# Swapping two jobs between ScalarE and VectorE in the fourth layer of a four-layer convolution chain

## The chip, the cores and the metric

The kernel runs on one core of a Trainium2 chip. Its time is the device time of one launch in microseconds (us). The kernel before takes 10413.11 us, the median of three runs (10410.79 to 10427.35).

## The reference

The input `x` is a float32 tensor of 16 images, 32 channels, 256 x 256 pixels. Four layers follow each other, each of the form `x = x + layer(_gn(x))`, where `_gn` normalises each image over pairs of channels (16 groups). Layer 1 (tag `l0` in the kernel) is a tile-wise normalisation, a PReLU and a 3x3 convolution; layer 2 (`l1`) is a 3x3 convolution with bias; layer 3 is a fractional Fourier transform with a 1x1 mix; layer 4 is a 1x1 projection, a depthwise 3x3 convolution, a batch normalisation, a GELU, offsets and a bilinear sampling. The part of layer 4 that is changed is the projection with the depthwise convolution:

```
out = jnp.einsum('oi,bihw->bohw', proj_w[:, :, 0, 0], x) + proj_b[None, :, None, None]
h = jax.lax.conv_general_dilated(out, dw_w, window_strides=(1, 1), padding=((1, 1), (1, 1)), feature_group_count=C, ...)
h = h + dw_b[None, :, None, None]
mean = h.mean(axis=(0, 2, 3))
var = h.var(axis=(0, 2, 3))
```

The kernel fuses projection and depthwise convolution into one 3x3 convolution of 32 to 32 channels, writes `h` to DRAM and keeps the mean and variance of each image for the batch normalisation, which a later phase applies.

## The kernel before

The program is a sequence of phases: `x_stats`, `conv_phase` (layer 1), `conv16_phase` with tag `l1` (layer 2), `fourier_phase`, `conv16_phase` with tag `l3` (layer 4's convolution), `sample_phase`. Each phase is a block in which every engine has its own written-out instruction stream, and the streams meet only through semaphores. There is no scheduler and no planner: the order on each engine is the order of the code.

`conv16_phase` (L754) serves layers 2 and 4; `fused` is true for layer 4. Partitions hold 4 image rows times 32 channels. An image is cut into 8 strips, 128 strips in all. For each strip:

- SyncE loads a strip with one more row into `raw`, and stores the result `res` to DRAM.
- ScalarE's `normalise` (L884) writes the normalised strip twice: as float16 into `up[k][:, 0]` (the high part) and as float32 into `exact`.
- GpSimd's `low` (L938) writes `exact - high` as float16 into `up[k][:, 1]` (the low part, L943). It waits for `pad_ready` of the strip before, so it never runs beside the copies of `below`.
- VectorE's `below` (L1072) makes the second operand `down`: one copy of all of `up` (L1080), and then, for the 32 partitions at each end, a copy shifted by one row (L1084). Then it raises `pad_ready`.
- TensorE multiplies `up` and `down` by the high and low parts of the weights (L981, 72 matmuls of 512 columns per strip) into one half of PSUM.
- The result is evicted from PSUM with a scale and a bias, and VectorE's `finish` (L1087) corrects the two edge columns (L1093) and, in the first and last strip of an image, one row (L1099), and takes `bn_stats` of the strip (L1115). After the last strip of an image it aggregates these (L1127, L1130).

Layers 2 and 4 differ in who does what. In layer 2, ScalarE makes the shifted copies of the high part (`shift_hi`, L899), VectorE those of the low part only (`kinds` is the slice 1 to 2, so L1084 copies 32x2064), and VectorE evicts PSUM (L1107), adding `raw`. There is no edge correction. In layer 4 before, VectorE makes the shifted copies of both parts (L1084 copies 32x4128), and ScalarE evicts (L908 in `evict`).

The order inside one turn of the loops, for strip `s`: ScalarE does `normalise(s+3)` and then `shift_hi(s+2)` in layer 2, or `evict(s)` in layer 4 before. VectorE does `below(s+2)`, then `finish(s)`. GpSimd does `low(s)` in order. The semaphores that carry this are `up_done` (ScalarE to GpSimd), `lo_done` (GpSimd to VectorE and ScalarE), `whole` (VectorE's large copy is done), `pad_ready` (VectorE to TensorE and GpSimd), `shifted_hi` (ScalarE to TensorE), `tile_done` (TensorE to the evicting engine), `taken` (evicted) and `fixed` (corrected, to SyncE's store).

Of the kernel before, what the change touches and what calls it, by code (L numbers as in the profile page):

```python
# [34 lines left out]
ALU = mybir.AluOpType  # L35
ACT = mybir.ActivationFunctionType
# [8 lines left out]
STRIPS = G // GS  # L45
# [708 lines left out]
def conv16_phase(nc, B, t, keep, tag, src, dst, weights, bias_col):  # L754
# [3 lines left out]
    fused = tag == "l3"  # L758
# [8 lines left out]
    with ExitStack() as ctx:  # L767
        def sb(name, shape, dt=FP32):
            return ctx.enter_context(nc.sbuf_tensor(f"{tag}_{name}", shape, dt))
# [3 lines left out]
        size = sb("size", [P, 8])  # L773
# [6 lines left out]
        res = [sb(f"res{k}", [P, GS * W]) for k in range(2)]  # L780
# [12 lines left out]
        ps = ctx.enter_context(nc.psum_tensor(f"{tag}_ps", [P, 2, NT, 512], FP32))  # L793
# [5 lines left out]
        Z = B if fused else 0  # L799
        N0 = Z * STRIPS  # L800
# [74 lines left out]
        def inside(tile):  # L875

            return tile.rearrange("p (g w) -> p g w", w=PW)[:, :, 1:W + 1]

        @block.scalar
        def _(act):  # L880
            act.wait_ge(to_act, turn + 1)
            nc.scalar.activation(a[:, :], a[:, :], ACT.Sqrt).then_inc(from_act, 1)

            def normalise(b, s, n, u2):  # L884
                k = s % LB
                act.wait_ge(loaded[k], (b * 2 + (Z * 2 + s // LB + 1)) * 32)
                act.wait_ge(tile_done[k % 2], u2 + (Z * STRIPS + 3))
                act.wait_ge(lo_done, n + (N0 + 1))
                act.sem_inc(act_passed, 1)
                for out in (inside(up[k][:, 0, :]), exact[k % 2][:, :, :]):  # L890
                    nc.scalar.activation(out, raw[s % RB][:, :, :], ACT.Identity, bias=n_bias[:, bass.ds(b, 1)],  # L891
                                         scale=n_scale[:, bass.ds(b, 1)]).then_inc(up_done, 1)

            def shift_hi(s, n):

                k = s % LB
                act.wait_ge(whole, n + (N0 + 1))
                for part in (slice(0, C), slice(3 * C, P)):
                    ins = nc.scalar.activation(down[k][part, 0, :], up[k][part, 0, PW:PW + ROWS], ACT.Identity)  # L899
                ins.then_inc(shifted_hi, 1)  # L900

            def evict(b, s):
                h = s % 2
                act.wait_ge(stored[h], (b * (STRIPS // 2) + (Z * (STRIPS // 2) + s // 2)) * 16 + 1)
                act.wait_ge(stat_w, b * STRIPS + (N0 + s - 1))
                for j in range(2):
                    act.wait_ge(tile_done[h], b * STRIPS + (Z * STRIPS + s // 2 * 2 + 6 + j))
                    nc.scalar.activation(res[h][:, j * 1024:(j + 1) * 1024],  # L908
                                         ps[:, h, 2 * j:2 * j + 2, :].rearrange("p j n -> p (j n)"), ACT.Identity,
                                         bias=size[:, 6:7], scale=size[:, 4:5]).then_inc(taken[h], 1)  # L910

            def body(b, last):
                after = None if last else act.snap(b + 1)
                for s in range(STRIPS):
                    n, s3, later = ahead(b, s, 3)
                    if not (last and later):
                        normalise(after if later else b, s3, n, b * STRIPS + (s + 3) // 2 * 2)
                    n, s2, later = ahead(b, s, 2)
                    if not fused and not (last and later):
                        shift_hi(s2, n)  # L920
                    if fused:
                        evict(b, s)

            act.wait_ge(norm_ready, was_ready + 1)
            act.wait_ge(cleared, (was_ready + 1) * LB)
            for s in range(3):
                normalise(0, s, s, s // 2 * 2)
                if not fused and s < 2:
                    shift_hi(s, s)
            act.wait_ge(w_ready, was_ready + 1)  # L930
            strips(act, body)

        @block.gpsimd
# [16 lines left out]
        @block.tensor  # L950
        def _(pe):
            pe.wait_ge(to_group, 2 * turn + 1)
            nc.tensor.matmul(ps[:, 1, 0, 0:B], keep["gavg"][:, :], m0[:, :], start=True, stop=True).then_inc(from_group, 1)
            pe.wait_ge(to_group, 2 * turn + 2)
            nc.tensor.matmul(ps[:, 1, 1, 0:B], keep["gavg"][:, :], b2[:, :], start=True, stop=True).then_inc(from_group, 1)
            pe.wait_ge(to_pe, was_asked + 1)
            nc.tensor.matmul(ps[0:1, 0, 0, 0:P], size[:, 0:1], eye[:, :], start=True, stop=True).then_inc(from_pe, 1)
            pe.wait_ge(to_pe, was_asked + 2)
            nc.tensor.matmul(ps[:, 0, 1, 0:2], ones[:, :], size[0:1, 2:4], start=True, stop=True).then_inc(from_pe, 1)
            if fused:  # L960
                pe.wait_ge(to_pe, was_asked + 3)
                for j in range(2):
                    ins = nc.tensor.matmul(ps[:, 1, 2 + j, :], ind_wb[:, :],
                                           ind[:, 2 * j:2 * j + 2, :].rearrange("p g w -> p (g w)").bitcast(BF16),
                                           start=True, stop=True)
                ins.then_inc(from_pe, 1)
            pe.wait_ge(w_ready, was_ready + 1)

            def body(b, last):
                for s in range(STRIPS):  # L970
                    n, k, h = b * STRIPS + s, s % LB, s % 2
                    pe.wait_ge(pad_ready, n + (N0 + 2))
                    if not fused:
                        pe.wait_ge(shifted_hi, n + 1)
                    pe.wait_ge(taken[h], b * STRIPS + (Z * STRIPS + s // 2 * 2 + 1))
                    for j in range(NT):
                        for kx in range(3):
                            for wts, part in ((w_hi, 0), (w_lo, 0), (w_hi, 1)):
                                for half in range(2):
                                    two = (up, down)[half][k][:, part, 2 * j * PW:(2 * j + 2) * PW].rearrange("p (g w) -> p g w", w=PW)  # L980
                                    ins = nc.tensor.matmul(ps[half * HALF:(half + 1) * HALF, h, j, :],  # L981
                                                           wts[:, half, kx, :], two[:, :, kx:kx + W],
                                                           start=(kx == 0 and wts is w_hi and part == 0),
                                                           stop=(kx == 2 and part == 1))
                        if j % 2:
                            ins.then_inc(tile_done[h], 1)

            with pe.Fori(0, B) as b:
                body(b, False)

        @block.vector
        def _(dve):
# [79 lines left out]
            def below(b, s):  # L1072

                n, k = b * STRIPS + s, s % LB
                dve.wait_ge(lo_done, n + (N0 + 3))
                edge = {0: (slice(3 * C, P), slice(0, PW)), STRIPS - 1: (slice(0, C), slice(ROWS, ROWS + PW))}.get(s)
                if edge:
                    nc.vector.memset(up[k][edge[0], :, edge[1]], 0.0).then_inc(edge_done, 1)
                    dve.wait_ge(edge_done, b * 2 + (Z * 2 + (1 if s == 0 else 2)))
                nc.vector.tensor_copy(down[k][:, :, :], up[k][:, :, 0:ROWS]).then_inc(whole, 1)  # L1080
                dve.wait_ge(whole, n + (N0 + 1))
                kinds = slice(0 if fused else 1, 2)
                for part in (slice(0, C), slice(3 * C, P)):
                    ins = nc.vector.tensor_copy(down[k][part, kinds, :], up[k][part, kinds, PW:PW + ROWS])  # L1084
                ins.then_inc(pad_ready, 1)

            def finish(b, s):  # L1087
                n, h, u2 = b * STRIPS + s, s % 2, b * STRIPS + (Z * STRIPS + s // 2 * 2)
                if fused:
                    dve.wait_ge(taken[h], u2 + 3)  # L1090
                    grid = res[h][:, :].rearrange("p (g w) -> p g w", w=W)
                    ends = grid[:, :, 0:W:W - 1]
# [7 lines left out]
                    ins.then_inc(fixed, 1)  # L1100
                    dve.wait_ge(fixed, n + 1)
                else:
                    dve.wait_ge(stored[h], (b * (STRIPS // 2) + s // 2) * 16 + 1)
                    dve.wait_ge(old_loaded[s % LB], (b * 2 + (s // LB + 1)) * 16)
                    for j in range(2):
                        dve.wait_ge(tile_done[h], u2 + (6 + j))
# [27 lines left out]
            for s in range(2):  # L1134
                below(0, s)
# [947 lines left out]
```

## Time and profile before

The profiled execution took 10419.24 us, with a span of 10417.5 us from its first to its last instruction, at a mean granted TensorE clock of 0.967.

| | PE | DVE | ACT | POOL |
|---|---|---|---|---|
| busy, us | 9499.0 | 8649.9 | 7338.6 | 4780.8 |
| share of the span | 91% | 83% | 70% | 46% |

PE is TensorE, DVE is VectorE, ACT is ScalarE, POOL is GpSimd. The shares are means over phases of different kinds. The changed phase runs from about 7585 us (its first instruction) to 8740 us; the phase of layer 2, which uses the same functions, from about 1769 us to 2895 us. A line such as L943 is a line of the kernel before.

### The profile page before, as it was taken

Reading aid. Unit: us, or ns where it says so; the run is one execution under the profiler, and the core shown is the slowest. Engines: PE = TensorE matmul, PEld = TensorE weight load, DVE = VectorE, ACT = ScalarE, POOL = GpSimd, SP = SyncE. Lnnn points to the kernel's source line nnn. Section 1 sums busy time; section 2 is a strip of 40 time slices with the busy share of each in tenths; the row PEclk is TensorE's granted clock in tenths of the full one; section 3 lists DMA queues with packets and bytes.
Section 4 is the critical chain, followed back from the end, with each engine's and each line's share of the span. In section 5 each row is a group of like instructions: output and inputs, shape, how many; then the busy total and the mean of one; then the engine's idle time right before and its main releaser. Section 6 shows DMA issues by size and latency. Waiting matters only on the chain. (4 is left out here: it accounts for less than half of the span.)

```text
span 10417.5 us, 144897 instructions
## 1 busy us (share of the span) xinstructions
PE 9499.0 (91%) x48709; PEld 4162.8 (40%) x48710; DVE 8649.9 (83%) x8796; ACT 7338.6 (70%) x5585; POOL 4780.8 (46%) x1495
## 2 busy tenths in 40 slices
PE   0399997999989999999999999999679998999999
PEld 0133332555534444444444444444234443444443
DVE  8777777899957888888888888888677777999998
ACT  0377775999957777777777777777467776666666
POOL 3277776555522222222222222222045556999998
PEclk6699998999999999999999999999889999999999
DMA  9666665999934666666666666666688888999998
GB/s 368 244 230 226 230 231 183 278 296 297 293 95 146 205 216 201 214 207 208 214 203 216 202 212 210 207 216 202 226 239 255 255 255 268 326 330 327 327 330 283
DMA packets 780801, 2518.35 MB, mean 242 GB/s; under 512 B 68176, under 2 KB 464976, under 8 KB 596304
## 3 DMA queue, kind: packets, MB, share of 16 engines
q1 hardware_dynamic: 780752, 2517.75, 74.4%
q8 instruction: 24, 0.39, 0.0%
q14 instruction: 25, 0.20, 0.0%
HBM read 1575.86 MB, written 941.62 MB: 242 GB/s over the span
## 5 line engine op out<-in xcount | busy, mean ns | idle before, releaser
L1638 PE MATMUL ft_psb<-col_m,ft_zh 128*128 128x512 f16 x8192 | 2436.1, 379 | 0.0
L981 PE MATMUL l_ps<-l_up,l_w_hi 128*64 128x512 f16 x6144 | 1879.9, 381 | 167.1 <-DVE l_down L1084 93.6
L981 PE MATMUL l_ps<-l_down,l_w_hi 128*64 128x512 f16 x6144 | 1882.8, 382 | 0.0
L1696 POOL CAST ft_xh<-ft_raw 128x2048 f16<-128x2048 f32 x128 | 241.9, 1889 | 3470.7 <-DVE ft_raw L1793 3470.7
L943 POOL TENSOR_TENSOR l_up<-l_exact,l_up 128x2304 f16<-128x2304 f32 x256 | 1137.2, 4442 | 1074.1 <-DVE l_down L1084 790.7
L1638 PE MATMUL ft_psb<-col_m,ft_zl 128*128 128x512 f16 x4096 | 1552.4, 379 | 0.0
L635 PE MATMUL l_ps<-l_pad,l_wt 128*64 128x512 f32 x6144 | 1320.7, 593 | 37.7 <-POOL l_pad L536 37.7
L1627 PE MATMUL ft_psa<-row_m,ft_xh 128*128 128x512 f16 x4096 | 1222.8, 380 | 49.9 <-DVE ft_zl L1787 32.6
L1787 DVE SCALAR_TENSOR_TENSOR ft_zl<-ft_psa,ft_zh 128x1024 f16<-128x1024 f32 x512 | 624.3, 1219 | 688.2 <-ACT ft_zh L1708 688.2
L1638 PEld LDWEIGHTS ft_psb<-col_m,ft_zh 128*128 128x128 f16 x8192 | 801.4, 98 | 966.9 <-ACT ft_y L1715 0.8
L981 PE MATMUL l_ps<-l_down,l_w_lo 128*64 128x512 f16 x3072 | 1168.5, 380 | 0.0
L981 PE MATMUL l_ps<-l_up,l_w_lo 128*64 128x512 f16 x3072 | 1167.0, 380 | 0.0
L1715 ACT ACTIVATE ft_y<-ft_psb 128x1024 f32<-128x1024 f32 x512 | 523.1, 1022 | 877.8 <-PE ft_psb L1638 877.8
L1328 PE MATMUL sp_ps<-sp_h,sp_woff 128*128 128x512 f32 x2048 | 930.7, 603 | 88.0 <-ACT sp_one_diag L1276 64.3
L981 PEld LDWEIGHTS l_ps<-l_up,l_w_hi 128*64 128x64 f16 x6144 | 673.1, 110 | 806.7 <-issue 141.4
L1257 ACT ACTIVATE sp_ps<-sp_ps 128x1024 f32<-128x1024 f32 x512 | 517.0, 1010 | 419.7 <-PE sp_ps L1328 419.7
L635 PEld LDWEIGHTS l_ps<-l_pad,l_wt 128*64 128x64 f32 x6144 | 433.6, 136 | 924.1 <-issue 924.1
L891 ACT ACTIVATE l_up<-l_raw,l_n_bias,l_n_scale 128x2304 f16<-128x2304 f32 x256 | 592.9, 2316 | 282.8 <-POOL l_up L943 258.8
L552 POOL TENSOR_TENSOR l_y<-l_even,l_odd 128x2304 f32<-128x2304 f32 x128 | 649.6, 5075 | 306.8 <-ACT l_odd L572 306.8
L1627 PE MATMUL ft_psa<-row_m,ft_xl 128*128 128x512 f16 x2048 | 777.2, 379 | 0.0
L1698 POOL TENSOR_TENSOR ft_xl<-ft_raw,ft_xh 128x2048 f16<-128x2048 f32 x128 | 762.5, 5957 | 10.2
L981 PEld LDWEIGHTS l_ps<-l_down,l_w_hi 128*64 128x64 f16 x6144 | 674.5, 110 | 22.7
(294 smaller groups left out, 19958.1 us busy)
## 6 DMA issues: line engine op xcount, KB each, us to landing
x_dram<-l_res SPq DMA_DIRECT2D x256, 1024.0 KB, 4.8
ft_pair<-both_dram SPq DMA_DIRECT2D x256, 1024.0 KB, 7.9
l_raw<-x_dram SPq DMA_DIRECT2D x224, 864.0 KB, 8.1
l_raw<-in_xr SPq DMA_DIRECT2D x128, 1280.0 KB, 7.2
xs_raw<-in_xr SPq DMA_DIRECT2D x128, 1024.0 KB, 4.8
ft_raw<-x_dram SPq DMA_DIRECT2D x512, 256.0 KB, 8.1
both_dram<-ft_mg SPq DMA_DIRECT2D x512, 256.0 KB, 7.0
both_dram<-ft_an SPq DMA_DIRECT2D x512, 256.0 KB, 3.4
```

Of the source, the lines that this page charges most:

```text
L552: nc.gpsimd.tensor_tensor(act_out[h][:, in_tile(h), :], even[h][:, in_tile(h), :], odd[h][:, in_tile(h), :], ALU.add) \
L635: ins = nc.tensor.matmul(ps[half * HALF:(half + 1) * HALF, h, j, :], wt[:, half, kx, :], window(pad[h], half, j, kx), start=(kx == 0), sto ...
L891: nc.scalar.activation(out, raw[s % RB][:, :, :], ACT.Identity, bias=n_bias[:, bass.ds(b, 1)], scale=n_scale[:, bass.ds(b, 1)]).then_inc(u ...
L943: nc.gpsimd.tensor_tensor(inside(up[k][:, 1, :]), exact[k % 2][:, :, :], inside(up[k][:, 0, :]), ALU.subtract).then_inc(lo_done, 1)
L981: ins = nc.tensor.matmul(ps[half * HALF:(half + 1) * HALF, h, j, :], wts[:, half, kx, :], two[:, :, kx:kx + W], start=(kx == 0 and wts is ...
L1257: nc.scalar.activation(flat, flat, ACT.Tanh).then_inc(th_ready, by)
L1328: ins = nc.tensor.matmul(ps[:, half, axis, j, :], woff[:, axis, :], hb[k][:, at:at + 512], start=True, stop=True)
L1627: ins = nc.tensor.matmul(ps_a[:, SLOT[i], wc, :], x[k][:, hc, i, wc * P:(wc + 1) * P], row_m[:, part, hc, :, :].rearrange("p a w -> p (a w)"),
L1638: ins = nc.tensor.matmul(ps_b[:, i % 2, pc, :], z[i][:, wc, im * W + pc * P:im * W + (pc + 1) * P], col_m[:, half, wc, 1 - im:3 - im, :].r ...
L1698: nc.gpsimd.tensor_tensor(xl[k][:, :, :, :], raw[k][:, :, :, :], xh[k][:, :, :, :], ALU.subtract) \
L1715: nc.scalar.activation(whole(y[k][:, i, :, :]), whole(ps_b[:, i % 2, :, :]), ACT.Identity, scale=1.0 / UP).then_inc(y_done, 1)
L1787: nc.vector.scalar_tensor_tensor(whole(zl[i][:, :, :]), whole(ps_a[:, SLOT[i], :, :]), 1.0 / UP, whole(zh[i][:, :, :]), ALU.mult, ALU.subt ...
```

## The change

In layer 4 the two jobs change places. ScalarE no longer evicts; it makes the shifted copies of the high part, as in layer 2. VectorE copies only the low part in L1084 and evicts PSUM in `finish`, with a `tensor_scalar` that multiplies by `size[:, 4:5]` and adds `size[:, 6:7]`. TensorE now waits for `shifted_hi` in layer 4 too. The edge correction, the row correction and the statistics stay on VectorE and follow the eviction there.

```diff
-            def evict(b, s):
-                h = s % 2
-                act.wait_ge(stored[h], ...)
-                act.wait_ge(stat_w, b * STRIPS + (N0 + s - 1))
-                for j in range(2):
-                    act.wait_ge(tile_done[h], b * STRIPS + (Z * STRIPS + s // 2 * 2 + 6 + j))
-                    nc.scalar.activation(res[h][:, j * 1024:(j + 1) * 1024],
-                                         ps[:, h, 2 * j:2 * j + 2, :]..., ACT.Identity,
-                                         bias=size[:, 6:7], scale=size[:, 4:5]).then_inc(taken[h], 1)
...
                     n, s2, later = ahead(b, s, 2)
-                    if not fused and not (last and later):
+                    if not (last and later):
                         shift_hi(s2, n)
-                    if fused:
-                        evict(b, s)
...
             for s in range(3):
                 normalise(0, s, s, s // 2 * 2)
-                if not fused and s < 2:
+                if s < 2:
                     shift_hi(s, s)
...
-                    if not fused:
-                        pe.wait_ge(shifted_hi, n + 1)
+                    pe.wait_ge(shifted_hi, n + (N0 + 1))
...
-                kinds = slice(0 if fused else 1, 2)
+                kinds = slice(1, 2)
...
+                dve.wait_ge(stored[h], (b * (STRIPS // 2) + (Z * (STRIPS // 2) + s // 2)) * 16 + 1)
                 if fused:
+                    for j in range(2):
+                        dve.wait_ge(tile_done[h], u2 + (6 + j))
+                        nc.vector.tensor_scalar(res[h][:, j * 1024:(j + 1) * 1024],
+                                                ps[:, h, 2 * j:2 * j + 2, :]...,
+                                                size[:, 4:5], size[:, 6:7], ALU.mult, ALU.add).then_inc(taken[h], 1)
                     dve.wait_ge(taken[h], u2 + 3)
```

One ordinary strip of layer 4 on VectorE, before (`below` of one strip, then `finish` of the strip two earlier; semaphores carry the prefix `conv_`):

```order
L1080 COPY l_down<-l_up 128x4128 [waits conv_lo_done]
L1084 COPY l_down<-l_up 32x4128 [waits conv_whole]
L1084 COPY l_down<-l_up 32x4128
L1093 TENSOR_TENSOR l_res<-l_res,l_edges 128x8x2 [waits conv_taken1]
L1101 REGISTER_ALU
L1115 BN_STATS l_sample_stats<-l_res 128x6 [waits conv_fixed]
L1115 BN_STATS l_sample_stats<-l_res 128x6 x3
```

The same place on VectorE now; the changed kernel's lines are numbered 13 lower in `below`, 7 lower at the corrections and 8 lower from `bn_stats` on, so that its L1067, L1071, L1086 and L1107 are L1080, L1084, L1093 and L1115 of before:

```order
L1067 COPY l_down<-l_up 128x4128 [waits conv_lo_done]
L1071 COPY l_down<-l_up 32x2064 [waits conv_whole]
L1071 COPY l_down<-l_up 32x2064
L1080 TENSOR_SCALAR l_res<-l_ps,l_size 128x1024 [waits conv_tile_done1,conv_stored1]
L1080 TENSOR_SCALAR l_res<-l_ps,l_size 128x1024 [waits conv_tile_done1]
L1086 TENSOR_TENSOR l_res<-l_res,l_edges 128x8x2 [waits conv_taken1]
L1094 REGISTER_ALU
L1107 BN_STATS l_sample_stats<-l_res 128x6 [waits conv_fixed]
L1107 BN_STATS l_sample_stats<-l_res 128x6 x3
```

The shifted copies have half the elements, and two evictions of half a strip each stand between them and the edge correction.

ScalarE at the start of layer 4 and in the first turn of its loop, the difference between the two kernels (+ is new):

```order
 L891 ACTIVATE l_up<-l_raw,l_n_bias,l_n_scale 128x9x256 [waits conv_tile_done0,conv_lo_done,conv_loaded0,conv_norm_ready,conv_cleared]
 L891 ACTIVATE l_exact<-l_raw,l_n_bias,l_n_scale 128x2304
+L899 ACTIVATE l_down<-l_up 32x2064 [waits conv_whole]
+L899 ACTIVATE l_down<-l_up 32x2064
 L891 ACTIVATE l_up<-l_raw,l_n_bias,l_n_scale 128x9x256 [waits conv_lo_done,conv_loaded1,conv_tile_done1]
 L891 ACTIVATE l_exact<-l_raw,l_n_bias,l_n_scale 128x2304
+L899 ACTIVATE l_down<-l_up 32x2064 [waits conv_whole]
+L899 ACTIVATE l_down<-l_up 32x2064
 L891 ACTIVATE l_up<-l_raw,l_n_bias,l_n_scale 128x9x256 [waits conv_lo_done,conv_loaded2,conv_tile_done0]
 L891 ACTIVATE l_exact<-l_raw,l_n_bias,l_n_scale 128x2304
```

Ahead of the loop, the shifted copies of strips 0 and 1, which wait for VectorE's large copy, now stand between the normalisations of strips 0, 1 and 2.

## Rows read from the trace of the kernel before

**Rows 1.** Waits, 7640 to 8730 us: who waited for whom, total us, times, longest.
```profile
POOL l_up L943 <- DVE l_down L1084: 525.7, 125, 4.7
```

**Rows 2.** Windows: stretch, its length, busy us of PE, PEld, DVE, ACT, POOL, granted clock, DMA.
```profile
8300.00:8500.00 200.00, 183.44 (x1658) 91.32 (x1656) 154.66 (x203) 154.16 (x93) 103.01 (x23) 1.00 0.87 254
```

**Rows 3.** Timeline of VectorE, layer 4: start us, duration us, instruction, [idle before].
```profile
8010.69 1.24 DVE L1080 COPY l_down<-l_up 128x4128 f16<-128x4128 f16 x1 [1.98 <-POOL l_up L943]
8011.97 2.47 DVE L1084 COPY l_down<-l_up 32x4128 f16<-32x4128 f16 x2
8014.46 0.19 DVE L1093 TENSOR_TENSOR l_res<-l_res,l_edges 128x16 f32<-128x16 f32 x1
```

**Rows 4.** Timeline of GpSimd, layer 4.
```profile
8006.26 4.40 POOL L943 TENSOR_TENSOR l_up<-l_exact,l_up 128x2304 f16<-128x2304 f32 x1 [4.04 <-DVE l_down L1084]
8014.70 4.40 POOL L943 TENSOR_TENSOR l_up<-l_exact,l_up 128x2304 f16<-128x2304 f32 x1 [4.04 <-DVE l_down L1084]
...
8049.26 4.67 POOL L943 TENSOR_TENSOR l_up<-l_exact,l_up 128x2304 f16<-128x2304 f32 x1 [4.04 <-DVE l_down L1084]
8058.59 4.68 POOL L943 TENSOR_TENSOR l_up<-l_exact,l_up 128x2304 f16<-128x2304 f32 x1 [4.66 <-DVE l_down L1084]
8067.31 4.41 POOL L943 TENSOR_TENSOR l_up<-l_exact,l_up 128x2304 f16<-128x2304 f32 x1 [4.04 <-DVE l_down L1084]
```

**Rows 5.** Timeline of VectorE, layer 2: end of one image, one strip of the next.
```profile
2428.54 2.47 DVE L1115 BATCH_NORM_STATS2 l_sample_stats<-l_res 128x6 f32<-128x512 f32 x4
...
2433.02 1.24 DVE L1080 COPY l_down<-l_up 128x4128 f16<-128x4128 f16 x1 [0.53 <-DVE stats L1130]
2434.29 1.39 DVE L1084 COPY l_down<-l_up 32x2064 f16<-32x2064 f16 x2
2435.72 2.48 DVE L1107 SCALAR_TENSOR_TENSOR l_res<-l_ps,l_size,l_raw 128x1024 f32<-128x1024 f32 x2
2438.32 2.47 DVE L1115 BATCH_NORM_STATS2 l_sample_stats<-l_res 128x6 f32<-128x512 f32 x4
2440.70 1.22 DVE L1080 COPY l_down<-l_up 128x4128 f16<-128x4128 f16 x1
```

**Rows 6.** Timeline of ScalarE, layer 2: the same instruction in two strips that follow each other.
```profile
2405.91 2.32 ACT L891 ACTIVATE l_up<-l_raw,l_n_bias,l_n_scale 128x2304 f16<-128x2304 f32 x1
...
2414.20 2.32 ACT L891 ACTIVATE l_up<-l_raw,l_n_bias,l_n_scale 128x2304 f16<-128x2304 f32 x1
```

**Rows 7.** Timeline of GpSimd and VectorE: one VectorE line in layers 2 and 4.
```profile
1791.19 4.59 POOL L943 TENSOR_TENSOR l_up<-l_exact,l_up 128x2304 f16<-128x2304 f32 x1 [6.55 <-ACT l_exact L891]
1791.55 4.63 DVE L1048 TENSOR_TENSOR l_w_lo<-l_wt,l_w_hi 128x384 f16<-128x384 f32 x1
...
7611.88 0.56 DVE L1048 TENSOR_TENSOR l_w_lo<-l_wt,l_w_hi 128x384 f16<-128x384 f32 x1
```

**Rows 8.** Timeline of VectorE, layer 4, end of an image.
```profile
8053.48 0.48 DVE L1130 TENSOR_SCALAR stats<-l_sample_mv 128x2 f32 x1
```

**Rows 9.** Timeline of GpSimd and VectorE in the Fourier phase.
```profile
5003.44 6.00 POOL L1698 TENSOR_TENSOR ft_xl<-ft_raw,ft_xh 128x2048 f16<-128x2048 f32 x1
...
5005.43 1.21 DVE L1787 SCALAR_TENSOR_TENSOR ft_zl<-ft_psa,ft_zh 128x1024 f16<-128x1024 f32 x1
```

**Rows 10.** Timeline of VectorE, setup of layer 4.
```profile
7617.35 1.28 DVE L1062 TENSOR_SCALAR l_inner<-l_ps,cols 128x1024 f32<-128x1024 f32 x1 [1.19 <-PE l_ps L963]
```

**Rows 11.** Source L1099: durations in ns, smallest, median, largest.
```profile
L1099 DVE TENSOR_TENSOR l_res<-l_res,l_last_row x16: 424/425/426, 7701.6 to 8736.0; 128x256 f32<-128x256 f32 x16
```

**Rows 12.** Timeline of VectorE: first and third large copy, layers 2 and 4.
```profile
1796.72 1.24 DVE L1080 COPY l_down<-l_up 128x4128 f16<-128x4128 f16 x1
...
1825.30 1.24 DVE L1080 COPY l_down<-l_up 128x4128 f16<-128x4128 f16 x1 [11.63 <-POOL l_up L943]
...
7620.54 1.24 DVE L1080 COPY l_down<-l_up 128x4128 f16<-128x4128 f16 x1
...
7637.45 1.24 DVE L1080 COPY l_down<-l_up 128x4128 f16<-128x4128 f16 x1 [4.73 <-POOL l_up L943]
```

More of the change, by code:

```diff
@@ L900, in shift_hi @@
                 ins.then_inc(shifted_hi, 1)
-            def evict(b, s):
-                h = s % 2
-                act.wait_ge(stored[h], (b * (STRIPS // 2) + (Z * (STRIPS // 2) + s // 2)) * 16 + 1)
-                act.wait_ge(stat_w, b * STRIPS + (N0 + s - 1))
-                for j in range(2):
-                    act.wait_ge(tile_done[h], b * STRIPS + (Z * STRIPS + s // 2 * 2 + 6 + j))
-                    nc.scalar.activation(res[h][:, j * 1024:(j + 1) * 1024],
-                                         ps[:, h, 2 * j:2 * j + 2, :].rearrange("p j n -> p (j n)"), ACT.Identity,
-                                         bias=size[:, 6:7], scale=size[:, 4:5]).then_inc(taken[h], 1)
             def body(b, last):
@@ L1088, in finish @@
                 n, h, u2 = b * STRIPS + s, s % 2, b * STRIPS + (Z * STRIPS + s // 2 * 2)
+                dve.wait_ge(stored[h], (b * (STRIPS // 2) + (Z * (STRIPS // 2) + s // 2)) * 16 + 1)
                 if fused:
+                    for j in range(2):
+                        dve.wait_ge(tile_done[h], u2 + (6 + j))
+                        nc.vector.tensor_scalar(res[h][:, j * 1024:(j + 1) * 1024],
+                                                ps[:, h, 2 * j:2 * j + 2, :].rearrange("p j n -> p (j n)"),
+                                                size[:, 4:5], size[:, 6:7], ALU.mult, ALU.add).then_inc(taken[h], 1)
                     dve.wait_ge(taken[h], u2 + 3)
@@ L1102, in finish @@
                 else:
-                    dve.wait_ge(stored[h], (b * (STRIPS // 2) + s // 2) * 16 + 1)
                     dve.wait_ge(old_loaded[s % LB], (b * 2 + (s // LB + 1)) * 16)
```

## The prediction

> **What bounds the kernel now.** I read the waits of layer 4's steady stretch first. The largest is GpSimd's subtraction L943, which waits 525.7 us in 125 of the 128 strips for VectorE's shifted copies L1084 [rows 1]. The windows next: over 200 us TensorE is busy 183, VectorE 155, ScalarE 154 and GpSimd 103 at a granted clock of 1.00 [rows 2], so no engine is full. Then the timelines of GpSimd and VectorE side by side. The subtraction that starts at 8006.26 ends at 8010.66 [rows 4]; the large copy starts at 8010.69, the two shifted copies follow at 8011.97 and end at 8014.44 [rows 3]; the next subtraction starts 0.26 us later, at 8014.70 [rows 4]. That is a closed ring, since the subtraction waits for `pad_ready` and the large copy for `lo_done`: 4.40 + 0.03 + 1.28 + 2.47 + 0.26 = 8.44 us, the strip's whole period. VectorE's edge correction at 8014.46 [rows 3] and the statistics behind it lie beside the subtraction and cost nothing now. At the end of an image the periods are 9.33 and 8.72 us [rows 4], 1.17 us over two plain ones.
>
> **The change, part by part.**
>
> *Shifted copies.* The pair falls from 2.47 us [rows 3] to the 1.39 us of the same shape in layer 2 [rows 5]. This is on the ring: -1.08 us per strip.
>
> *ScalarE.* It gives up the evictions and takes over layer 2's shifted copies, with the same `normalise`. In layer 2 its strips follow each other every 8.29 us [rows 6]; that is its floor here, and it lies below the period of before.
>
> *Eviction on VectorE.* A `tensor_scalar` of 128x1024 from PSUM took 1.28 us once [rows 10], layer 2's pair of evictions 2.48 us [rows 5]. From the start of the large copy (C) the evictions begin at C + 1.27 + 1.43 = C + 2.70 and end near C + 5.3. The subtraction of the next strip starts 0.26 us behind the shifted copies, at C + 1.27 + 1.39 + 0.26 = C + 2.92, and ends at C + 7.32. It hides the evictions with 2.0 us to spare, so their exact price does not enter the sum.
>
> *Edge correction.* Here I expect the loss. L1093 adds two operands that both lie in SBUF. Before, it was issued 0.02 us after the shifted copies and 0.24 us ahead of the next subtraction [rows 3, 4]. Now the evictions stand ahead of it, so it is issued near C + 5.3, in the middle of the subtraction (C + 2.92 to C + 7.32). The trace of before shows what such an instruction does there. L1048, also an addition-type instruction with both operands in SBUF, takes 0.56 us in layer 4, but 4.63 us in layer 2, where it was issued 0.36 us after a subtraction started: that ended at 1795.78, L1048 at 1796.18 [rows 7]. Size does not help: L1130, with two elements per partition, took 0.48 us and ended at 8053.96, 0.03 us after the subtraction that started at 8049.26 [rows 4, 8]. An instruction with one operand in PSUM is not held: L1787 takes 1.21 us in the middle of a GpSimd subtraction [rows 9].
>
> The Trainium skill, "SBUF — State Buffer", section "Who interferes with whom", says why: VectorE's second read port is GpSimd's only one, so that a VectorE instruction with two SBUF inputs and a GpSimd instruction that reads SBUF exclude each other for a whole instruction, while one with at most one SBUF input, outside the two-port modes, does not contend. It speaks against this change, and the rows above agree (4.63 us against 0.56 us). By it the eviction is free and the edge correction is not, which is the sum below.
>
> So L1093 ends about 0.05 us after the subtraction, near C + 7.37. The statistics follow it; from their start to the next large copy layer 2 has 2.38 us [rows 5]. The next large copy thus starts at C + 7.37 + 0.03 + 2.38 = C + 9.78, later than any other engine asks (ScalarE: 8.29). There the ring closes again: copies, subtraction, correction and statistics in a row, 9.78 us per strip. Against 8.44 that is +1.34 us. With no holding at all VectorE would need 1.27 + 1.43 + 2.60 + 0.22 + 2.38 = 7.9 us [rows 3, 5]; that is the lower bound (below ScalarE's floor), 9.78 the upper one as long as the evictions are not held. I take the upper, since both held instructions in these rows (L1048, L1130) waited to the end.
>
> From the third strip to the last there are 125 such steps: 125 x 1.34 = **+168 us**.
>
> *Ends of images.* Every plain step of VectorE is now exposed, so what is added at an image's end is too: two row corrections of 0.425 us [rows 11], 0.9 us with their gaps, and the aggregation, 4.48 us from the statistics to the next large copy instead of 2.38 [rows 5], hence 2.1. Together 3.0 us, of which 1.17 was paid before: +1.83 us, for 15 to 16 images **+28 us**. The memsets of the edge strips stand on the ring in both kernels and cancel.
>
> *Start of the phase.* ScalarE now waits for the large copy of strip 0 before it normalises strip 1, and again for strip 2. In layer 2, which starts in this order, the third large copy comes 28.58 us after the first; in layer 4 before, 16.91 us [rows 12]. **+11.7 us**. A few us at the last strips, where TensorE waits for ScalarE's copies, I leave out.
>
> *TensorE.* It needs 183.44/200 x 8.44 = 7.7 us per strip [rows 2, 4] and now also waits for `shifted_hi`, which ScalarE raises within the same period. Its results are evicted two periods later, so it has slack of several us. Its idle time grows from 0.7 to about 2 us per strip. *Loads and stores* move only with the period; their demand per us falls.
>
> Sum: 168 + 28 + 12 = +208 us, about 2%. Against the profiled execution that is 10419 + 208 = 10627 us. The median lies 6 us below that execution, which gives **10,621 us**.
>
> **The rivals.**
>
> *The edge correction is not held* (a 128x16 addition slips in between). For it: it takes 0.19 us in [rows 3]; but there it is issued ahead of the subtraction. Then VectorE's 7.9 us plus the image ends make 8 x 7.9 + 3.0 = 66.2 us per image, ScalarE's 8 x 8.29 = 66.3, against 8 x 8.44 + 1.17 = 68.7 before. That is -2.4 x 16 + 12 = -26 us: 10,387 us, faster. Against it stand L1048 and L1130. This is what would hold if layer 4 were a copy of layer 2, which has no edge correction. Chance 0.08.
>
> *GpSimd gives way partly*, so that the correction comes in at some point of the subtraction: between the two, around 10,400 to 10,580 us. No row shows a GpSimd instruction give way once running. Chance 0.04.
>
> *The evictions are held too.* A `tensor_scalar` with SBUF operands is (L1130), and none from PSUM stands beside a subtraction in this trace; [rows 9] shows only that a PSUM operand with one SBUF operand is free, and [rows 10] was alone. Then the first eviction holds the subtraction back to about C + 3.98, it ends at C + 8.4, the second eviction at C + 9.7, and the correction and the statistics bring the next copy to C + 12.3: another 2.5 x 125 = +315 us, near 10,935 us. Decisive is whether the second eviction ends before or after the subtraction. Chance 0.05.
>
> **How the numbers follow.** The forecast has 0.83: 10,621 us. Its own uncertainty is 0.25 us in the period (when the held correction ends, how the statistics start), 125 x 0.25 = 31 us, and some us at the ends, so 10,585 to 10,662 us. The rivals lie outside of this range with 0.17, so it is also the range for 8 in 10. What a measurement of this kernel can tell from no change is about 0.2%, 21 us. Slower by more: the forecast, the held evictions and nearly all of the case between, 0.91. Faster by more: most of the first rival, 0.07. Within: 0.02.
>
> **What would show it.** In the profile of the changed kernel the edge correction should take some 2 us instead of 0.19 and end within 0.1 us of the end of a subtraction; each eviction should take about 1.3 us and the subtraction 4.4; large copies should follow each other every 9.8 us; VectorE should hardly ever be idle, TensorE idle about 2 us per strip at a granted clock that stays at 1.00, and ScalarE should wait for the large copy. If the edge correction keeps its 0.19 us, the argument is wrong and the phase shorter than before; if the subtractions stretch beyond 5 us or an eviction beyond 2, the evictions are held as well. A fall of the granted clock in TensorE's gaps would lengthen the phase in a way that the sum leaves out.

## The result, and the profile after

The changed kernel takes 10635.74 us, the median of four runs (10623.29 to 10655.25), where the kernel before took 10412.07 in four. The ratio on record is 1.0207, with a 95% interval from 1.0193 to 1.0222: slower, by some 215 us by this ratio; the two medians lie 224 us apart. The prediction was 10,621 us in a range of 10,585 to 10,662.

The profiled execution took 10642.25 us. First the busy times from its page, to be held against the table of before:

```profile
span 10640.5 us, 145064 instructions
PE 9552.1 (90%) x48709; PEld 4290.1 (40%) x48710; DVE 9066.2 (85%) x9052; ACT 7541.2 (71%) x5585; POOL 4771.0 (45%) x1495
```

VectorE has 416 us more of busy time than before. How much of that is work and how much is standing still does not show here; a held instruction counts as busy.

The waits of the fourth layer, 7650 to 8950 us (who waited for whom, total us, times, longest):

```profile
POOL l_up L931 <- DVE l_down L1071: 732.0, 125, 8.1
PE l_ps L968 <- DVE l_res L1080: 243.1, 116, 4.9
ACT l_down L899 <- DVE l_down L1067: 243.0, 126, 6.3
```

Before, one wait of this kind, the subtraction's, stood at 525.7 us [rows 1]. Now three engines wait for VectorE, and the subtraction waits longer for shifted copies that have become shorter.

A stretch of 200 us (its length, busy us of PE, PEld, DVE, ACT and POOL, granted clock, DMA share, GB/s), to be held against [rows 2]:

```profile
8300.00:8500.00 200.00, 162.87 (x1396) 95.41 (x1394) 193.59 (x211) 159.88 (x78) 83.74 (x19) 0.94 0.74 215
```

VectorE went from 155 to 194 of 200 us, GpSimd fell from 103 to 84. Which of VectorE's instructions fills the time, its timeline shows (start us, duration us, instruction), with the two subtractions of the same stretch behind it:

```profile
8004.16 1.22 DVE L1067 COPY l_down<-l_up 128x4128 f16<-128x4128 f16 x1
8005.41 1.39 DVE L1071 COPY l_down<-l_up 32x2064 f16<-32x2064 f16 x2
8006.83 2.60 DVE L1080 TENSOR_SCALAR l_res<-l_ps,l_size 128x1024 f32<-128x1024 f32 x2
8009.46 2.06 DVE L1086 TENSOR_TENSOR l_res<-l_res,l_edges 128x16 f32<-128x16 f32 x1
8011.56 2.47 DVE L1107 BATCH_NORM_STATS2 l_sample_stats<-l_res 128x6 f32<-128x512 f32 x4
8013.94 1.22 DVE L1067 COPY l_down<-l_up 128x4128 f16<-128x4128 f16 x1
...
8007.07 4.41 POOL L931 TENSOR_TENSOR l_up<-l_exact,l_up 128x2304 f16<-128x2304 f32 x1 [5.38 <-DVE l_down L1071]
8016.86 4.41 POOL L931 TENSOR_TENSOR l_up<-l_exact,l_up 128x2304 f16<-128x2304 f32 x1 [5.38 <-DVE l_down L1071]
```

The edge correction, 16 elements per partition, takes 2.06 us. It is issued at 8009.46, in the middle of the subtraction that runs from 8007.07 to 8011.48, and it ends at 8011.52, 0.04 us after that subtraction. In [rows 3] the same instruction took 0.19 us. Copy follows copy after 8013.94 - 8004.16 = 9.78 us; before it was 8.44.

The tile's own view gives all 128 of them (smallest, median, largest in ns), and the timeline the first of the last three strips, when no subtraction is left:

```profile
L1086 DVE TENSOR_TENSOR l_res<-l_res,l_edges x128: 186/2053/2071, 7659.7 to 8956.4; 128x16 f32<-128x16 f32 x128
...
8945.20 0.19 DVE L1086 TENSOR_TENSOR l_res<-l_res,l_edges 128x16 f32<-128x16 f32 x1
```

It is the same instruction, with the same wait for the evictions just ahead of it, and it takes 0.19 us as soon as GpSimd is silent. In each of the other 125 strips it is issued inside a subtraction and ends 0.03 to 0.06 us behind it.

### The profile page after: what moved, and what is told of

Same layout as the page of the kernel before. It is cut to its first block and busy times, and to the rows that moved or that the text cites. A ratio compares the mean times of both kernels' runs of the same rounds, so it can differ in the third digit from the quotient of the medians.

```text
span 10640.5 us, 145064 instructions
## 1 busy us (share of the span) xinstructions
PE 9552.1 (90%) x48709; PEld 4290.1 (40%) x48710; DVE 9066.2 (85%) x9052; ACT 7541.2 (71%) x5585; POOL 4771.0 (45%) x1495
## 5 line engine op out<-in xcount | busy, mean ns | idle before, releaser
L968 PE MATMUL l_ps<-l_up,l_w_hi 128*64 128x512 f16 x6144 | 1915.5, 387 | 335.4 <-DVE l_res L1080 243.1
L968 PE MATMUL l_ps<-l_down,l_w_hi 128*64 128x512 f16 x6144 | 1921.2, 388 | 0.0
L899 ACT ACTIVATE l_down<-l_up 32x2064 f16<-32x2064 f16 x512 | 981.9, 1918 | 304.4 <-DVE l_down L1067 301.2
L968 PE MATMUL l_ps<-l_down,l_w_lo 128*64 128x512 f16 x3072 | 1189.8, 387 | 0.0
L968 PE MATMUL l_ps<-l_up,l_w_lo 128*64 128x512 f16 x3072 | 1188.5, 387 | 0.0
```

## The experiments

Theory: VectorE's edge correction has two operands in SBUF and is issued while GpSimd's subtraction runs; it is held, that is, started and not finished until the subtraction ends, and so copies, subtraction, correction and statistics follow one another instead of overlapping. Rival: VectorE simply has more work than fits (two evictions per strip are added, less than half as much is taken away), and the correction's 2 us are only where that shows. The first two experiments take the hold away and leave all of the work; the next two do one half of the change alone; the last three test the price of the start and the best order that follows from the theory.

In all of them an image is measured from a large copy to the one eight strips later, and the start of the phase from the first large copy to the third.

| kernel | us, median | ratio to before, 95% | image, us | start, us |
|---|---|---|---|---|
| before | 10412 to 10415 | 1 | 69.5 | 16.9 |
| changed | 10635.74 | 1.0207 (1.0193 to 1.0222) | 82.4 | 28.5 |
| e1_edge_from_psum | 10419.81 | 1.0007 (0.9998 to 1.0017) | 68.9 | 28.5 |
| e2_edge_early | 10427.95 | 1.0016 (1.0005 to 1.0027) | 69.1 | 28.5 |
| e3_evict_only | 10760.76, one run | | 91.0 | 16.9 |
| e4_shift_only | 10690.84, one run | | 86.2 | 28.5 |
| e5_carry_start | 10366.76 | 0.9960 (0.9946 to 0.9974) | 66.6 | 14.8 |
| e6_psum_start | 10409.05 | 0.9997 (0.9988 to 1.0006) | 68.9 | 14.7 |
| e7_start_order | 10619.64 | 1.0202 (1.0186 to 1.0217) | 82.4 | 14.7 |

**One operand from PSUM.** The correction is computed anew from PSUM, so that only one large operand of it lies in SBUF; the row correction of an image's first and last strip is made in the same way. The place, the size and the wait for the evictions stay. The half of PSUM is given free only after the correction.

```diff
-                    ins = nc.vector.tensor_tensor(ends, ends, edges[:, :]..., ALU.add)
+                    ins = nc.vector.scalar_tensor_tensor(
+                        ends, made[:, :, 0:W:W - 1], size[:, 4:5],
+                        inner[:, 1, 0:W:W - 1]..., ALU.mult, ALU.add)
```

> The changed kernel, with the edge correction (and the row correction) made from PSUM: one scalar_tensor_tensor with one operand in PSUM and one in SBUF, issued at the same place behind the evictions; nothing else. Theory 'held' (a correction with two SBUF operands waits for the end of the GpSimd subtraction): this form is not held, the correction takes about 0.25 us instead of 2.05, VectorE needs 1.27 + 1.43 + 2.63 + 0.25 + 0.03 + 2.38 = 8.0 us per strip, ScalarE 8.29; the period falls from 9.79 to about 8.3 us and the time to about 10,395 us (10,380 to 10,415). Rival 'work' (VectorE is slower simply because it got 1.4 us more work per strip): the work is the same within 0.1 us, so the period stays near 9.8 us and the time near 10,630 us.

VectorE's timeline of one strip, and the subtractions of this strip and the next:

```profile
8102.54 1.24 DVE L1067 COPY l_down<-l_up 128x4128 f16<-128x4128 f16 x1
8103.81 1.40 DVE L1071 COPY l_down<-l_up 32x2064 f16<-32x2064 f16 x2
8105.24 2.60 DVE L1080 TENSOR_SCALAR l_res<-l_ps,l_size 128x1024 f32<-128x1024 f32 x2
8107.87 0.24 DVE L1087 SCALAR_TENSOR_TENSOR l_res<-l_ps,l_size,l_inner 128x16 f32<-128x16 f32 x1
8108.26 2.47 DVE L1111 BATCH_NORM_STATS2 l_sample_stats<-l_res 128x6 f32<-128x512 f32 x4
8110.65 1.22 DVE L1067 COPY l_down<-l_up 128x4128 f16<-128x4128 f16 x1
...
8105.48 4.43 POOL L931 TENSOR_TENSOR l_up<-l_exact,l_up 128x2304 f16<-128x2304 f32 x1 [4.21 <-DVE l_down L1071]
8113.57 4.41 POOL L931 TENSOR_TENSOR l_up<-l_exact,l_up 128x2304 f16<-128x2304 f32 x1 [3.66 <-DVE l_down L1071]
```

At the same place behind the evictions, in the middle of a subtraction, the correction now takes 0.24 us (0.24 or 0.25 in all 128 strips), and the subtractions follow each other every 8.09 us instead of 9.79. Of the change's 215 us all but some 7 are gone (ratio 1.0007), with all of VectorE's added work still there. That work does set the pace now, but a faster one than before's 8.44 us: the rival falls as the cause of the loss.

My number was 25 us too low, though. It corresponds to an image of 8 x 8.0 + 3.0 = 67.0 us, and an image takes 68.9. The plain strip is 8.09 us, since 0.15 us pass between the end of the correction (8108.11) and the statistics; whether that is due to the separate signal that frees PSUM in this kernel was not tried. Over plain strips an image has 68.9 - 8 x 8.09 = 4.2 us: 3.3 at its end, where I had 3.0, and 0.9 in the two strips with a memset, which I had left out. The period of 8.3 us that I expected from ScalarE does not show in the plain strips either: ScalarE's 8.29 us limit an image (66.3 us), not each strip of it.

The experiment changes the form of the instruction together with the place of an operand. Which of the two matters, the trace of the kernel before tells, in other phases:

```profile
5038.53 6.00 POOL L1698 TENSOR_TENSOR ft_xl<-ft_raw,ft_xh 128x2048 f16<-128x2048 f32 x1
5041.65 5.03 DVE L1806 SCALAR_TENSOR_TENSOR ft_d<-ft_sq 128x2048 f32<-128x2048 f32 x1
...
7420.58 2.29 DVE L1806 SCALAR_TENSOR_TENSOR ft_d<-ft_sq 128x2048 f32<-128x2048 f32 x1
...
9512.74 3.58 POOL L1234 TENSOR_TENSOR sp_dx<-sp_x 128x2040 f32<-128x2040 f32 x1
9514.33 1.23 DVE L1435 TENSOR_TENSOR sp_ps<-sp_ps,sp_vert 128x1024 f32<-128x1024 f32 x1
```

L1806 has the form of the new correction, but both of its operands lie in SBUF: it takes 5.03 us when it is issued inside a GpSimd instruction, and 2.29 when GpSimd is silent. L1435 has the form of the old correction, but one operand in PSUM: it takes 1.23 us inside a GpSimd instruction, as in all of its 128 executions. So it is the operand's place and not the form.

**Ahead of the subtraction.** The correction keeps both operands in SBUF, and is issued one turn later, directly behind the shifted copies, where it stood in the kernel before. This is done for seven of eight strips; the last of an image is finished at once, so that the aggregation keeps its place.

```diff
-                    finish(b, s)
+                    if s:
+                        finish(b, s - 1, ("correct",))
+                    finish(b, s, ("evict",))
+                    if s:
+                        finish(b, s - 1, ("stats",))
+                    if s == STRIPS - 1:
+                        finish(b, s, ("correct", "stats"))
```

> The changed kernel, with the same edge correction on the same two SBUF operands, but one strip later, right behind the shifted copies of the next turn and ahead of the next evictions (statistics behind those), for seven of the eight strips of an image; the eighth is corrected as in the changed kernel. Theory 'held': issued within 0.1 us of the shifted copies it comes in before the next subtraction starts (0.26 us behind them), takes 0.19 us, and the period falls to about 8.3 us for those seven strips; about 10,410 us (10,390 to 10,440). Rival 'work': every instruction of VectorE is still there, so 9.8 us and about 10,630 us. A second rival, that the form with two SBUF operands is slow behind an eviction whatever GpSimd does: the correction stays at 2 us.

VectorE's timeline of one strip with its subtraction, and then the copy after an image's end:

```profile
8106.17 1.39 DVE L1071 COPY l_down<-l_up 32x2064 f16<-32x2064 f16 x2
8107.60 0.19 DVE L1088 TENSOR_TENSOR l_res<-l_res,l_edges 128x16 f32<-128x16 f32 x1
...
8108.30 4.40 POOL L931 TENSOR_TENSOR l_up<-l_exact,l_up 128x2304 f16<-128x2304 f32 x1 [3.87 <-ACT l_exact L891]
...
8125.31 1.24 DVE L1067 COPY l_down<-l_up 128x4128 f16<-128x4128 f16 x1 [2.08 <-POOL l_up L931]
```

The instruction of the change, unaltered, takes 0.19 us when it is issued 0.7 us ahead of the subtraction, and the ratio falls from 1.0207 to 1.0016. The Trainium skill, "SBUF — State Buffer", section "Who interferes with whom", puts it so: "Issue order, not op shape, decides who blocks." The trace agrees: the correction takes 0.19 us ahead and 2.05 us behind, the subtraction 4.40 or 4.41 in both cases. When VectorE comes first and is still at work, it is the subtraction that waits. This row of the kernel before is a correction of a whole row of the image, also with two operands in SBUF, issued 0.01 us ahead of the first 4.67 us subtraction of [rows 4]:

```profile
8049.25 0.42 DVE L1099 TENSOR_TENSOR l_res<-l_res,l_last_row 128x256 f32<-128x256 f32 x1
```

All 31 subtractions of layer 4 there that take 4.67 or 4.68 us instead of 4.40 stand behind such a row; in the changed kernel none of 128 takes more than 4.42.

In the strip of e2_edge_early shown above, the subtraction is released by ScalarE's L891; between two ends of images the large copies now come every 7.4 to 8.4 us, paced by VectorE in some strips and by ScalarE in others. What remains of the loss is the two ends: the image's end, where VectorE finishes two strips in a row and then idles 2.08 us for the next subtraction, and the start.

**Evictions alone.** VectorE evicts, but keeps the shifted copies of both parts; ScalarE makes none.

```diff
-                    if not (last and later):
+                    if not fused and not (last and later):
                         shift_hi(s2, n)
...
-                kinds = slice(1, 2)
+                kinds = slice(0 if fused else 1, 2)
```

> One half of the change alone: VectorE evicts, with the correction behind it, but keeps the shifted copies of both parts as before; ScalarE makes none. Theory 'held': ring 1.27 + 2.47 + 0.26 + 4.41 + 0.05 + 0.03 + 2.38 = 10.87 us per strip, +2.43 x 125 + 28 = +332 us, about 10,745 us, correction 2 us long. Rival 'work': 1.27 + 2.50 + 2.63 + 0.22 + 2.38 = 9.0 us per strip, about 10,510 us.

```profile
8110.03 2.59 DVE L1081 TENSOR_SCALAR l_res<-l_ps,l_size 128x1024 f32<-128x1024 f32 x2
8112.66 2.05 DVE L1087 TENSOR_TENSOR l_res<-l_res,l_edges 128x16 f32<-128x16 f32 x1
...
8110.27 4.40 POOL L931 TENSOR_TENSOR l_up<-l_exact,l_up 128x2304 f16<-128x2304 f32 x1 [7.00 <-DVE l_down L1072]
8121.12 4.40 POOL L931 TENSOR_TENSOR l_up<-l_exact,l_up 128x2304 f16<-128x2304 f32 x1 [6.45 <-DVE l_down L1072]
```

These are rows of VectorE and then of GpSimd. The correction is held again: issued at 8112.66, it ends at 8114.71, 0.04 us after the subtraction (8114.67). The period is 10.85 us, the changed kernel's 9.78 and the 1.08 us of longer shifted copies.

**Shifted copies alone.** ScalarE makes the shifted copies of the high part and still evicts, as the kernel before does with `evict`; VectorE copies the low part only.

```diff
+            def evict(b, s):
+                ...
                         shift_hi(s2, n)
+                    if fused:
+                        evict(b, s)
...
-                        nc.vector.tensor_scalar(res[h][:, j * 1024:(j + 1) * 1024], ...).then_inc(taken[h], 1)
```

> The other half alone: ScalarE makes the shifted copies of the high part and still evicts. Both theories: ScalarE is the bound with 4.45 + 3.87 + 2.3 = 10.6 us per strip, about 10,690 us; the correction then comes after the subtraction has ended and takes 0.19 us, so this run prices the move of the eviction, not the hold. If the ring of GpSimd and VectorE were still the bound, 7.4 us of ring would give a gain instead.

```profile
8112.35 0.19 DVE L1092 TENSOR_TENSOR l_res<-l_res,l_edges 128x16 f32<-128x16 f32 x1 [5.19 <-ACT l_res L908]
8122.80 0.19 DVE L1092 TENSOR_TENSOR l_res<-l_res,l_edges 128x16 f32<-128x16 f32 x1 [5.20 <-ACT l_res L908]
...
8100.00:8300.00 200.00, 155.76 (x1340) 92.14 (x1342) 103.53 (x164) 194.88 (x113) 80.57 (x19) 0.96 0.70 205
```

Now ScalarE is the bound: 195 of 200 us busy in the last row, VectorE at 104 and waiting 5.2 us in each strip for an eviction. The correction, issued when the subtraction is over, takes 0.19 us. So each half of the change alone is worse than both together, as far as one run each can tell: each half gives one engine more work and takes none from it (VectorE in the last kernel, ScalarE in this one). What the pair still costs is the hold and the start.

**The best order that follows.** All eight strips get the order of e2_edge_early, by carrying the correction of an image's last strip, its statistics and the aggregation into the first turn of the next image; and ScalarE normalises strips 0, 1 and 2 before it makes the first two shifted copies. The diff is against e2_edge_early.

```diff
+                        elif not first:
+                            finish(ago, STRIPS - 1, ("correct",))
...
-                        if s == STRIPS - 1:
-                            finish(b, s, ("correct", "stats"))
+                        elif not first:
+                            finish(ago, STRIPS - 1, ("stats",))
+                            aggregate(ago)
...
-                if s < 2:
+                if not fused and s < 2:
                     shift_hi(s, s)
+            if fused:
+                for s in range(2):
+                    shift_hi(s, s)
```

> The changed kernel with the order of e2_edge_early for all eight strips (the correction of an image's last strip, its statistics and the aggregation are carried into the first turn of the next image), and with ScalarE normalising strips 0, 1 and 2 ahead of the shifted copies of strips 0 and 1, as the kernel before does. All arithmetic is the changed kernel's. If the hold of the edge correction by the subtraction is all that made the change slow, every strip is bound by ScalarE at about 8.29 us, an image by 8 x 8.29 = 66.3 to 67.5 us against 69.5 before, and the start gives its 11 us back: 10,350 to 10,390 us, faster than before. If VectorE's extra work were the reason (two evictions more per strip), the order could not bring the time under the kernel before: 10,410 us or more.

VectorE's row corrections of two successive images, and a window:

```profile
8112.61 0.18 DVE L1091 TENSOR_TENSOR l_res<-l_res,l_edges 128x16 f32<-128x16 f32 x1
8112.83 0.42 DVE L1097 TENSOR_TENSOR l_res<-l_res,l_last_row 128x256 f32<-128x256 f32 x1
...
8179.43 0.42 DVE L1097 TENSOR_TENSOR l_res<-l_res,l_last_row 128x256 f32<-128x256 f32 x1
...
8300.00:8500.00 200.00, 191.31 (x1730) 114.72 (x1732) 193.03 (x259) 198.27 (x97) 106.86 (x25) 1.00 0.91 266
```

An image takes 8179.43 - 8112.83 = 66.60 us, ScalarE is busy 198 of 200 us, and the kernel is faster than both: 10366.76 us, ratio 0.9960 (0.9946 to 0.9974). The edge correction takes 0.17 to 0.19 us in all 128 strips. The work on VectorE is that of the changed kernel, instruction by instruction; it is busy for as large a share as there (193 of 200 us), but it gets 259 instructions done in the time instead of 211.

**The start.** In e6_psum_start and e7_start_order, the kernel of e1_edge_from_psum and the changed kernel get only ScalarE's order of the start, the second part of the diff above.

> The kernel of e1_edge_from_psum with ScalarE normalising strips 0, 1 and 2 ahead of the first two shifted copies. If the start of the phase cost the 11.7 us of the prediction's sum, and only that stands between e1 and the kernel before: about 10,408 us (10,400 to 10,416), third large copy about 17 us after the first. If the late third copy is absorbed later in the phase (its strips catch up), no change against e1: about 10,420 us.

> The changed kernel with only the order at the start of the phase turned back (ScalarE normalises strips 0, 1 and 2 and then makes the shifted copies of strips 0 and 1). The prediction priced this order at 11.7 us: then 10,624 us, ratio about 1.0196 to 1.020, third large copy about 17 us after the first. If later strips make the delay good: 10,635 us, ratio 1.0207 as the changed kernel.

The first three large copies of the changed kernel, and then those of e7_start_order:

```profile
7625.87 1.24 DVE L1067 COPY l_down<-l_up 128x4128 f16<-128x4128 f16 x1
7640.13 1.24 DVE L1067 COPY l_down<-l_up 128x4128 f16<-128x4128 f16 x1 [11.60 <-POOL l_up L931]
7654.39 1.23 DVE L1067 COPY l_down<-l_up 128x4128 f16<-128x4128 f16 x1 [11.60 <-POOL l_up L931]
```

```profile
7614.17 1.24 DVE L1070 COPY l_down<-l_up 128x4128 f16<-128x4128 f16 x1
7621.53 1.24 DVE L1070 COPY l_down<-l_up 128x4128 f16<-128x4128 f16 x1 [4.70 <-POOL l_up L934]
7628.91 1.23 DVE L1070 COPY l_down<-l_up 128x4128 f16<-128x4128 f16 x1 [4.72 <-POOL l_up L934]
```

The third copy comes 28.52 us after the first, and 14.74 with the other order. I had expected 17 us, as in the kernel before; it is 2.2 us less, twice the 1.08 us by which the shifted copies are shorter. Later strips do not make it good, since an image takes 82.4 us in both. The medians agree with a loss of 11 to 16 us: 10635.74 against 10619.64, and 10419.81 against 10409.05. They were taken beside kernels before of 10412 to 10415 us, and the intervals of the ratios overlap, so it is the copies that show the size.

## Why the prediction was right, point by point, and where not

**The hold.** It was read from two rows of before in which other instructions stood beside a subtraction [rows 7, 8], and it came as read: 2.05 us instead of 0.19, ending some 0.04 us after the subtraction, in 125 of 128 strips. The two experiments that remove it by different means (an operand from PSUM, an earlier place) both remove the loss of the plain strips. The first two rivals (not held, GpSimd gives way partly) are out with it.

**The period.** Predicted 9.78 us, measured 9.78 to 9.79. The evictions, priced near 1.3 us each, took 1.34 and 2.60 as a pair, and they do lie beside the subtraction, which kept its 4.41 us. The third rival (evictions held too) is therefore out.

**Ends of images, memsets.** From the third large copy to the last, 125 steps, the changed kernel takes 200 us more than before, where the sum had 168 + 28 = 196. The image grew by 82.4 - 69.5 = 12.9 us; predicted were 8 x 1.34 + 1.83 = 12.55. The rest is small: an image's end costs 2.0 instead of 1.83, and the strips with a memset did not cancel fully.

**Start.** Predicted 28.58 us for the third large copy, measured 28.52: +11.6 against +11.7.

**Last strips.** Left out as "a few us"; from the last large copy to the last aggregation 21.0 us pass instead of 17.6, +3.5 us. With it layer 4 is longer by 11.6 + 200.2 + 3.5 = 215 us, against the predicted 208. The profiled execution is longer by 223 us; the other 8 lie outside of the layer, 5 of them ahead of it. The first large copies of layer 4 in the nine traces stand between 7605 and 7631 us, though the layers ahead are the same code, so this part is scatter; behind the layer the nine traces take 1677 to 1680 us. So the miss of 15 us is made of 4 us at the ends of images and in the strips with a memset, 3.5 in the left-out last strips and 8 of scatter outside the layer; the period has no part in it.

**The clock: wrong.** The prediction said that the granted clock would stay at 1.00 in TensorE's gaps. It was 0.94 from 8300 to 8500 us; of the two levels, 1.2 and 2.4 GHz, some of the stretch was granted the lower. Two instructions of TensorE behind a gap, and two windows:

```profile
8319.09 0.61 PE L968 MATMUL l_ps<-l_up,l_w_hi 128*64 128x512 f16 x1 [4.44 <-DVE l_res L1080]
8349.00 0.38 PE L968 MATMUL l_ps<-l_up,l_w_hi 128*64 128x512 f16 x1 [1.80 <-DVE l_res L1080]
...
8320.00:8330.00 10.00, 10.00 (x76) 5.29 (x74) 9.73 (x12) 8.02 (x5) 4.07 (x2) 0.77 0.76 222
8330.00:8360.00 30.00, 24.69 (x226) 14.54 (x224) 29.55 (x31) 25.69 (x13) 13.86 (x4) 1.00 0.76 219
```

In the three plain strips of the last row TensorE idles 1.7 to 1.8 us each, as foreseen, and the clock stays at 1.00. At the image's end it idles 4.44 us, and behind that gap stands the 0.77; from 8370 to 8380 us it is 0.89, behind an idle time of 2.21 us at a strip with a memset. The prediction had reckoned with the plain strips alone. That the lower clock costs nothing here follows from the period only: it came out at 9.79 us, the sum of steps in which TensorE has no part, and VectorE does not wait for TensorE from 7650 to 8950 us.

**The first rival's price.** No kernel here has the correction of the change unheld in its place, so the 10,387 us can't be tested as they stand. e1_edge_from_psum comes closest, at 10,420, but there 0.39 us pass from the correction's start to the statistics, where the unheld correction in the changed kernel's last strips needs 0.22; without the difference in 125 strips, 21 us, the estimate would be about 10,399. What was mis-sized in the rival's sum is small: the end of an image, 3.3 us in e1_edge_from_psum and not 3.0, and the last strips, left out there too. The two strips with a memset are missing on both of its sides (the image of before is 69.5 us and not 68.7) and nearly cancel.

## What to carry to other kernels

When an instruction is moved on one engine, look at what comes to stand beside what: the loss here came from an instruction that the change did not touch, a 16-element addition that slid from just ahead of GpSimd's subtraction into the middle of it. A duration in a profile belongs to the place as much as to the instruction, and a row in which another instruction of the same operand kind stands in such a place prices it better than its own row elsewhere. Such an instruction can be moved to one side, or one of its operands read from PSUM, and then the work that made room for it has to be weighed on every engine: here the swap pays 0.4%, some 47 us, once the correction stands ahead of the subtraction in every strip and the start is put in order. How much the carried end of an image alone would give the kernel before was not tried; an image's end costs 1.17 us there over plain strips, so by an estimate it is at most 19 of the 47 us.

## What was not expected of the hardware

The granted clock fell in stretches in which TensorE was busier than before. It was 1.00 before, with TensorE busy 183 of 200 us [rows 2], and 1.00 in e5_carry_start, at 191; but from 8100 to 8300 us it was 0.98 in e1_edge_from_psum, at 187, and 0.97 in e2_edge_early, at 188. From 7700 to 8700 us TensorE's longest wait was 1.4 us before and 1.5 in e5_carry_start, but 2.9 in e1_edge_from_psum, 3.5 in e2_edge_early and 4.5 in the changed kernel. In the stretch of e4_shift_only shown above the clock was 0.96. No run here shows a price for it, since TensorE did not set the pace in any of these stretches.

A held instruction leaves no idle time behind: the trace counts the 1.87 us of standing still in each correction as VectorE's work. Of the 416 us that VectorE's busy time grew, 125 x 1.87 = 234 us are of this kind.
